# Attention layer of a four-layer graph kernel: its projection in plain fp32 instead of three products of halves, with new orders of work on all engines

### What is the reference?

```python
h = relu(layernorm(x)); x = x + L0(h, adj)   # 8 heads of 32: tanh(adj * Xc Xp^T) Xp, relu
h = relu(layernorm(x)); x = x + L1(h, adj)   # L (h W + b), L = D^-1/2 (A + I) D^-1/2
h = relu(layernorm(x)); x = x + L2(h, adj)   # the layer changed here
h = relu(layernorm(x)); x = x + L3(h, adj)   # three graph convolutions, 256 -> 256 each
# L2: x is 128 nodes x 256 per graph
Wh = einsum('bsi,io->bso', h, W)             # 256 -> 256: the projection of the change
e = leaky_relu(Wh @ a[:256] + swapaxes(Wh @ a[256:], 1, 2), 0.2)
out = elu(einsum('bst,bto->bso', softmax(where(adj > 0.5, e, -9e15), axis=1), Wh))
```

### What was edited?

The attention layer's projection is made in plain fp32 for all graphs (ATT_HALVES is empty), so a graph has 2 plain products where it had 6 of fp32r. ScalarE's relu then writes the full fp32 tile `hT`. The splits of the attention weights (`att_hi` on ScalarE, `att_lo` on GpSimd) and the lo part of each graph's rows (`relu2_lo` on VectorE, 8 steps) no longer run, as their entries have left START. The second layer stays in halves (GCN_HALVES holds all streams). Nearly all other numbers of START are new, and with them the order of the steps on all engines.

```diff
@@ START @@
...
-    gcn_hi=(15.51,),
-    gcn_lo=(16.18,),
-    att_cols=(17.4,),
-    att_hi=(25.38,),
-    att_lo=(32.13,),
-    degrees=(14.46, 21.58, 21.25, 23.62),
-    adj_mask=(14.78, 34.18, 21.07, 23.05),
-    lap_b=(28.51, 23.32, 30.48, 12.9),
-    relu2=(34.6, 40.62, 44.39, 41.24, 43.81, 53.3, 53.9, 49.06),
-    relu2_lo=(35.26, 41.03, 45.73, 41.66, 44.34, 53.74, 54.4, 50.02),
-    wh=(36.4, 41.93, 47.19, 42.66, 45.48, 55.74, 55.01, 50.7),
-    normalise3=(48.52, 51.11, 58.42, 54.91, 60.91, 67.39, 64.17, 62.12),
-    ah=(49.4, 51.87, 59.13, 56.47, 62.33, 68.85, 65.09, 63.21),
-    conv3=(69.29, 65.54, 78.87, 75.22, 83.77, 83.33, 81.03, 82.9),
-    residual3=(70.24, 66.39, 79.51, 75.86, 84.4, 83.97, 81.67, 83.54),
...
+    gcn_hi=(19.21,),
+    gcn_lo=(24.22,),
+    att_cols=(17.91,),
+    degrees=(17.58, 16.61, 17.26, 16.93),
+    adj_mask=(16.41, 46.25, 22.46, 44.47),
+    lap_b=(10.28, 19.92, 11.78, 26.3),
+    relu2=(35.92, 39.45, 45.03, 42.76, 43.29, 52.07, 54.09, 49.74),
+    wh=(36.75, 39.91, 45.82, 43.2, 44.57, 52.54, 55.25, 50.18),
+    normalise3=(48.61, 50.04, 57.54, 55.92, 61.75, 68.56, 65.31, 61.26),
+    ah=(49.26, 51.4, 58.85, 57.01, 62.56, 69.42, 66.14, 62.01),
+    conv3=(66.48, 69.3, 79.73, 78.65, 83.08, 82.44, 80.16, 82.33),
+    residual3=(72.89, 80.72, 81.4, 81.06, 84.01, 83.58, 81.74, 83.15),
...
@@ -143,8 +140,12 @@
     LAST = STREAMS - 1
 
 
+    GCN_HALVES = (0, 1, 2, 3)
+    ATT_HALVES = ()
     SUPPORT2_HALVES = (0, 1, 2)
     SUPPORT3_HALVES = (0, 1, 2)
+
+    in_halves = {1: GCN_HALVES, 2: ATT_HALVES}
 
     WARM_UPS = 11
     EPS = 1e-5
@@ -466,9 +467,10 @@
 
             def chunks_out(l):
                 def step(q):
+                    s = q // PAIR
+                    to = hT_r[s][0] if s in in_halves[l] else hT[s]
                     act.wait_ge(s_hT_ps[l], nth(f"transpose{l}", q))
-                    nc.scalar.activation(chunks_of(hT_r[q // PAIR][0], q), bank_chunks(q),
-                                         ACT.Relu).then_inc(s_hT_hi[l], 1)
+                    nc.scalar.activation(chunks_of(to, q), bank_chunks(q), ACT.Relu).then_inc(s_hT_hi[l], 1)
                 return step
 
             def square(l):
@@ -775,6 +777,11 @@
                 for k in range(KC):
                     last = mm_halves(o, cut(srcT, ALL, k, part(q % PAIR, N)), cut(w, ALL, k, ALL),
                                      k == 0, k == KC - 1)
+                return last
+
+            def by_nodes_whole(o, q, w, srcT):
+                for k in range(KC):
+                    last = mm(o, srcT[:, k, part(q % PAIR, N)], w[:, k, :], k == 0, k == KC - 1)
                 return last
 
             def by_graphT(o, q, f, src):
@@ -885,9 +892,16 @@
                 last.then_inc(s_att_ps, 1)
 
             def gcn(q):
-                pe.wait_ge(s_w_lo["gcn"], 1)
-                pe.wait_ge(s_hT_lo[1], nth("relu1_lo", q))
-                by_nodes(bank_of(q)[:, 0:D], q, Wg_r, hT_r[q // PAIR]).then_inc(s_gcn_ps, 1)
+                s = q // PAIR
+                if s in GCN_HALVES:
+                    pe.wait_ge(s_w_lo["gcn"], 1)
+                    pe.wait_ge(s_hT_lo[1], nth("relu1_lo", q))
+                    last = by_nodes(bank_of(q)[:, 0:D], q, Wg_r, hT_r[s])
+                else:
+                    pe.wait_ge(s_w_gcn, 16)
+                    pe.wait_ge(s_hT_hi[1], nth("relu1", q))
+                    last = by_nodes_whole(bank_of(q)[:, 0:D], q, Wg_sb, hT[s])
+                last.then_inc(s_gcn_ps, 1)
 
             def laplacian(q):
                 s, g = divmod(q, PAIR)
@@ -896,9 +910,16 @@
                 mm(bank_of(q)[:, 0:D], lapT[s][:, part(g, N)], u[s][:, part(g, D)]).then_inc(s_lap_ps, 1)
 
             def att_project(q):
-                pe.wait_ge(s_w_lo["att"], 1)
-                pe.wait_ge(s_hT_lo[2], nth("relu2_lo", q))
-                by_nodes(bank_of(q)[:, 0:D + 2], q, Wa_r, hT_r[q // PAIR]).then_inc(s_wh_ps, 1)
+                s = q // PAIR
+                if s in ATT_HALVES:
+                    pe.wait_ge(s_w_lo["att"], 1)
+                    pe.wait_ge(s_hT_lo[2], nth("relu2_lo", q))
+                    last = by_nodes(bank_of(q)[:, 0:D + 2], q, Wa_r, hT_r[s])
+                else:
+                    pe.wait_ge(s_wa, 2 * KC)
+                    pe.wait_ge(s_hT_hi[2], nth("relu2", q))
+                    last = by_nodes_whole(bank_of(q)[:, 0:D + 2], q, Wa_sb, hT[s])
+                last.then_inc(s_wh_ps, 1)
 
             def spread_sources(q):
                 s, g = divmod(q, PAIR)
@@ -933,9 +954,7 @@
                     else:
                         pe.wait_ge(s_w_convs[l + 1], 16)
                         pe.wait_ge(s_conv[l], nth(f"conv{l + 1}_out", s))
-                        for k in range(KC):
-                            last = mm(bank_of(q)[:, 0:D], hT[s][:, k, part(g, N)], Wc_sb[l + 1][:, k, :], k == 0,
-                                      k == KC - 1)
+                        last = by_nodes_whole(bank_of(q)[:, 0:D], q, Wc_sb[l + 1], hT[s])
                     last.then_inc(s_sup_ps[l], 1)
                 return step
```

More of the change, by code:

```diff
@@ L6 @@
 START = dict(
-    heads_hi=(7.41,),
-    heads_lo=(9.66,),
-    gcn_hi=(15.51,),
-    gcn_lo=(16.18,),
-    att_cols=(17.4,),
-    att_hi=(25.38,),
-    att_lo=(32.13,),
[L14 to L42, removed]
-    degrees=(14.46, 21.58, 21.25, 23.62),
-    lap_a=(22.37, 26.98, 31.18, 25.26),
-    adj_mask=(14.78, 34.18, 21.07, 23.05),
-    lap_b=(28.51, 23.32, 30.48, 12.9),
-    lap_c=(29.32, 29.9, 35.43, 27.93),
@@ L48 @@
[L48 to L64, removed]
@@ L65 @@
-    transpose2=(33.99, 40.19, 43.61, 40.41, 43.39, 52.31, 52.77, 48.64),
-    relu2=(34.6, 40.62, 44.39, 41.24, 43.81, 53.3, 53.9, 49.06),
-    relu2_lo=(35.26, 41.03, 45.73, 41.66, 44.34, 53.74, 54.4, 50.02),
-    wh=(36.4, 41.93, 47.19, 42.66, 45.48, 55.74, 55.01, 50.7),
[L69 to L79, removed]
@@ L80 @@
-    stats3=(45.34, 48.77, 55.91, 52.34, 57.91, 65.52, 61.97, 59.18),
-    variance3=(46.73, 49.49, 56.77, 53.34, 58.64, 65.97, 62.75, 60.13),
-    scale3=(47.17, 49.7, 56.98, 53.55, 59.12, 66.18, 62.97, 60.35),
-    normalise3=(48.52, 51.11, 58.42, 54.91, 60.91, 67.39, 64.17, 62.12),
-    residual2_bias=(67.31, 64.1, 68.01, 70.11, 69.41, 70.81, 64.82, 68.71),
-    ah=(49.4, 51.87, 59.13, 56.47, 62.33, 68.85, 65.09, 63.21),
-    ah_out=(50.04, 52.51, 59.78, 57.47, 64.94, 69.5, 65.74, 63.86),
-    ah_lo=(52.67, 53.0, 60.22, 59.52, 67.08, 69.91, 66.75, 66.06),
@@ L88 @@
[L88 to L98, removed]
@@ L99 @@
-    support3_out=(67.89, 64.68, 77.56, 74.71, 83.11, 82.39, 80.37, 81.23),
-    conv3=(69.29, 65.54, 78.87, 75.22, 83.77, 83.33, 81.03, 82.9),
-    residual3=(70.24, 66.39, 79.51, 75.86, 84.4, 83.97, 81.67, 83.54),
-    store=(170.71, 166.85, 179.97, 176.32, 184.9, 184.45, 182.13, 184.0),
+    heads_hi=(7.11,),
+    heads_lo=(11.32,),
+    gcn_hi=(19.21,),
+    gcn_lo=(24.22,),
+    att_cols=(17.91,),
+    conv1_w_hi=(19.72,),
+    conv1_w_lo=(20.61,),
+    conv2_w_hi=(21.19,),
+    conv2_w_lo=(28.95,),
@@ new lines @@
+    conv3_w_hi=(24.79,),
+    conv3_w_lo=(30.28,),
+    bias_less_one=(31.52,),
+    stats0=(3.14, 3.66, 6.38, 6.05, 8.42, 8.09, 11.94, 10.8),
+    variance0=(3.6, 4.12, 6.83, 6.7, 8.87, 8.94, 13.41, 11.26),
+    scale0=(3.86, 4.77),
+    normalise0=(4.71, 5.63, 9.0, 9.3, 10.5, 10.21, 16.11, 14.68),
+    scale0p=(None, 7.09, 9.2, 13.67),
+    transpose0g=(5.18, 6.09),
+    relu0g=(5.88, 6.57),
+    project0g=(7.11, 8.31),
+    project_out=(9.48, 15.67, 17.33, 24.08),
+    transform=(10.36, 16.96, 20.36, 25.11),
@@ new lines @@
+    transform_out=(11.53, 18.13, 21.71, 26.38),
+    to_nodes=(13.11, 19.83, 27.96, 28.49),
+    nodes_out=(13.95, 20.71, 29.01, 29.49),
+    scores=(12.18, 18.79, 23.07, 27.03),
+    mask_scores0=(13.48, 21.33, 25.56, 29.51),
+    tanh0=(14.72, 23.14, 27.12, 31.65),
+    mask_scores1=(14.98, 20.2, 24.43, 28.38),
+    tanh1=(16.38, 22.19, 28.07, 29.97),
+    attend=(17.5, 24.25, 29.66, 32.96),
+    attend_out=(20.24, 25.41, 30.91, 34.32),
+    back=(20.9, 26.29, 31.56, 35.61),
+    residual0=(22.66, 23.7, 27.78, 27.11, 32.51, 33.11, 37.78, 36.43),
@@ new lines @@
+    degrees=(17.58, 16.61, 17.26, 16.93),
+    lap_a=(21.98, 18.87, 17.74, 26.99),
+    adj_mask=(16.41, 46.25, 22.46, 44.47),
+    lap_b=(10.28, 19.92, 11.78, 26.3),
+    lap_c=(23.02, 23.6, 25.73, 38.4),
+    transpose0=(None, 9.77, 10.97, 16.57),
+    relu0=(None, 10.46, 12.01, 18.61),
+    relu0_lo=(None, 12.26, 12.84, 19.33),
+    project=(None, 13.64, 15.05, 21.66),
+    normalise1=(23.12, 24.16, 31.02, 28.12, 33.45, 34.04, 39.09, 37.52),
+    square1=(25.89, 32.6, 33.26, 36.19, 35.06, 35.46, 40.5, 40.1),
@@ new lines @@
+    scale1=(27.92, 33.19, 34.29, 37.49, 35.65, 39.81, 43.01, 40.72),
+    transpose1=(25.75, 30.78, 32.04, 30.95, 33.94, 40.45, 39.49, 38.32),
+    relu1=(26.86, 31.39, 33.0, 33.66, 34.8, 43.02, 41.85, 39.19),
+    relu1_lo=(27.45, 31.8, 33.71, 34.68, 35.21, 45.59, 42.46, 39.6),
```

(44 more changed lines are left out.)

### What does the profiler show before the change?

The page is one execution under the profiler, slowest core; times in us unless marked ns, Lnnn a source line. Parts: engine busy times, 40 slices in busy tenths (PEclk is TensorE's granted clock), DMA queues, the critical chain, the costliest instruction groups (busy, mean ns, idle before and its releaser), DMA issues.

```text
span 95.8 us, 2259 instructions; the slowest of 8 cores (92.7 to 95.8 us)
## 1 busy us (share of the span) xinstructions
PE 86.2 (90%) x778; PEld 76.4 (80%) x778; DVE 71.5 (75%) x208; ACT 65.7 (69%) x177; POOL 52.6 (55%) x122
## 2 busy tenths in 40 slices
PE   5965988999977798969999999899999999999980
PEld 5954967978965685758998898697998999999960
DVE  0255886996999999999999899897899715411640
ACT  6014064999966999948898798998997467338330
POOL 3232543040976999577688868586979894000000
PEclk9999589999999999999999999999999999999999
DMA  2989989910000000000000000000000101010114
GB/s 57 154 178 316 276 213 262 312 47 0 10 0 0 3 0 7 0 3 0 0 7 0 0 0 0 0 3 7 0 0 0 52 3 62 3 48 6 55 55 164
DMA packets 6155, 5.52 MB, mean 58 GB/s; under 512 B 640, under 2 KB 5376, under 8 KB 6144
## 3 DMA queue, kind: packets, MB, share of 16 engines
q1 hardware_dynamic: 6144, 5.38, 21.0%
HBM read 4.33 MB, written 1.05 MB: 56 GB/s over the span
## 4 chain that ended last, share of the span: by engine, by line
PE 43%; DVE 18%; ACT 13%; POOL 10%; DMA 7%; issue 5%; SPq 1%; DVEq 0%; POOLq 0%; ACTq 0%
PE bank L758 24%; PE score_ps L758 16%; DMA Wp_sb<-w_heads 7%; POOL rstd L386 5%; DVE scores_sb L661 4%; DVE xn L632 3%; DVE mask L652 3%; ACT u L542 2%; POOL rstd L383 2%; DVE x_res L671 2%; ACT wh L523 2%; ACT squared L478 1%; DVE x_out L740 1%; POOL rstd L397 1%; ACT xn L485 1%
## 5 line engine op out<-in xcount | busy, mean ns | idle before, releaser
L661 DVE TENSOR_TENSOR scores_sb<-score_ps,adjT 128x1024 f32<-128x1024 f32 x8 | 9.6, 1214 | 0.9 <-PE score_ps L758 0.9
L386 POOL TENSOR_TENSOR rstd<-rstd,minus_half 128x1 f32<-128x1 f32 x16 | 9.4, 589 | 1.3
L512 ACT ACTIVATE scores_sb<-scores_sb 128x1024 f32<-128x1024 f32 x8 | 8.3, 1056 | 1.2 <-DVE scores_sb L661 1.1
L478 ACT ACTIVATE squared<-xn 128x256 f32<-128x256 f32 x16 | 6.6, 415 | 2.6 <-DVE xn L632 2.6
L599 DVE BATCH_NORM_STATS2 stats<-x_in 128x6 f32<-128x256 f32 x8 | 3.3, 422 | 5.5 <-DMA x_in<-x 5.5
L632 DVE TENSOR_SCALAR xn<-x_res,sums 128x256 f32<-128x256 f32 x16 | 6.7, 422 | 0.1
L359 POOL TENSOR_TENSOR W_r_lo<-W_sb,W_r_hi 128x512 fp32r<-128x512 f32 x3 | 3.9, 1305 | 4.8 <-ACT W_r_hi L455 4.8
L485 ACT ACTIVATE xn<-x_res,shift,rstd 128x256 f32<-128x256 f32 x8 | 4.8, 599 | 1.6 <-POOL shift L400 1.6
L758 PE MATMUL score_ps<-zeros 128*128 128x128 f32 x22 | 5.0, 424 | 1.0 <-POOL zeros L345 1.0
L562 ACT ACTIVATE u<-score_ps 128x256 f32<-128x256 f32 x8 | 3.0, 380 | 4.0 <-PE score_ps L758 4.0
L438 POOL TENSOR_TENSOR x_res<-x_res,b_sb 128x256 f32<-128x256 f32 x8 | 5.7, 746 | 0.1
(11 more groups left out here) (181 smaller groups left out, 342.1 us busy)
## 6 DMA issues: line engine op xcount, KB each, us to landing
out_x<-x_out SPq DMA_DIRECT2D x8, 128.0 KB, 1.8
x_in<-x SPq DMA_DIRECT2D x3, 256.0 KB, 6.4
W_sb<-w_conv SPq DMA_DIRECT2D x3, 256.0 KB, 7.0
adjT<-adj_t SPq DMA_DIRECT2D x4, 128.0 KB, 6.2
adj_in<-adj SPq DMA_DIRECT2D x4, 128.0 KB, 5.2
x_in<-x SPq DMA_DIRECT2D x2, 128.0 KB, 3.1
Wp_sb<-w_heads SPq DMA_DIRECT2D x1, 256.0 KB, 6.5
Wg_sb<-w_gcn SPq DMA_DIRECT2D x1, 256.0 KB, 5.0
```

Source lines behind the costliest of these rows:

```text
L386: nc.gpsimd.tensor_tensor(inv_std, inv_std, minus_half[:, 0:1], ALU.pow).then_inc(s_rstd[l], 1)
L478: nc.scalar.activation(squared[s][:, g, :], xn[s][:, g, :], ACT.Square, scale=1.0 / D, accum_out=squares[s][:, g:g + 1]).then_inc(s_square ...
L512: nc.scalar.activation(t, t, ACT.Tanh).then_inc(s_tanh[i], 1)
L661: nc.vector.tensor_tensor(scores_sb[s % SCORE_BUFFERS][:, part(i, HALF), :].rearrange("p r (c n) -> p (r c) n", n=PN), score_ps[:, part(i, ...
```

### What were the times without the change?

| | |
|---|---|
| three executions | 97.45, 96.16, 97.20 us; median 97.2 us |
| profiled execution | span of its slowest core 95.8 us (the eight cores: 92.7 to 95.8 us); its own time is not listed apart from the three |
| TensorE matmul busy | 86.2 us, 90% of the span |
| TensorE weight load busy | 76.4 us, 80% |
| VectorE busy | 71.5 us, 75% |
| ScalarE busy | 65.7 us, 69% |
| GpSimd busy | 52.6 us, 55% |
| chain that ended last | PE 43%, DVE 18%, ACT 13%, POOL 10%, DMA 7%, issue 5% |

### What was expected?

It took VectorE to set the end before 50 us and increasingly TensorE after. From 97.2 us it took 1.1 (VectorE's relief) and 0.7 (waits), added 0.8 (TensorE's work): 96.2 us; predicted 96.3 us, between 94.6 and 98.3 us.

### What happened to the run time?

Faster: a run takes 3.4% less time than it did.

| | before | after |
|---|---|---|
| executions, beside each other on one chip | median 97.16 us (96.16 to 97.45, 4 executions) | median 93.42 us (93.2 to 94.55, 4 executions) |
| ratio | 1 | 0.966, 95% interval 0.958 to 0.974 |
| profiled execution | span 95.8 us | time 93.2 us, span 91.3 us |

The kernel became 3.4% faster. The prediction had 96.3 us in a range from 94.6 to 98.3 us. Some executions of every kernel are slower, with cores at a lower granted clock; ratios and intervals leave these out.

What follows compares the result with a forecast made beforehand.

Steps and rivals of the forecast that it cites:

- VectorE sets the end before 50 us: Claimed that VectorE, busy 9.82 of 10 us from 40 us, sets the end before 50 us, then increasingly TensorE.
- The new order takes a wait out, 0.7 us: Claimed the new order may remove waits such as the 1.29 us mask in the chain at 40 us; counted 0.7 us gain.
- One GpSimd step of 1.3 us less: The change removes one GpSimd step of 1.3 us; listed among the removed work, with no term in the sum.
- The eight remainder steps count a third, 1.1 us: Eight removed VectorE steps, 3.3 us in all; only the third before 50 us brings TensorE work earlier, 1.1 us gain.
- TensorE's extra work, 1.2 us in all and 0.8 us on the path: Plain products add 0.15 us per graph on TensorE; the five to six graphs projected after 48 us cost 0.8 us.
- The other side, about 99 us: TensorE limits from 45 us, VectorE's relief buys nothing, 1.2 us is paid, an early step awaits a load; slower by over 2%: 0.13.

### Why was the prediction wrong?

The prediction forecast 96.3 us, from 97.2 - 1.1 - 0.7 + 0.8 = 96.2 us, where 93.42 us were measured (ratio 0.966). The direction was right, the size was about a quarter of the real one, and the time fell below the range.

**The main cause.** In the kernel before, VectorE steps that read and write SBUF alone were held up behind GpSimd's splits of weights in the first 41 us: three of four masks took 1.19 to 1.38 us in place of 0.28 us, a centring step 1.11 in place of 0.35 us. In the kernel after all four masks take 0.28 us. That this sets the time is shown from both sides: with nothing but three masks moved to a time at which GpSimd is idle, the kernel before went to 0.980 of its time (94.16 us beside 96.03 us); with two masks of the kernel after put back beside GpSimd steps, its ratio went from 0.966 to 0.991. The whole new order, with the projection left in halves, gave 0.985.

**The second part** is the plain projection, 1.9% in the old order (0.981) and again in the new one (0.985 to 0.966), but by two ways. In the old order it is the two splits of the attention weights that a plain projection does not need: with the splits put back the ratio was 1.000, with ScalarE's alone 0.991. GpSimd's had held up two VectorE steps by 1.9 us; ScalarE's stood 0.5 us before the first layer's attention result. In the new order the splits do not explain it. With the projection in halves again, splits included, the masks and, on seven of eight cores, the centring steps stayed as short as in the kernel after, the last residual of the first layer started at the same time (39.9 beside 40.0 us), and the 1.3 us by which VectorE's last step came later arose behind it. There the projection's remainder steps and products lie; they were not taken apart in that order.

**VectorE sets the end before 50 us: right as far as it was tested.** Delays of VectorE before 41 us reach the end nearly in full. With only the masks moved the last masking of scores started 1.3 us earlier (median of the cores), the last residual of the first layer 2.2 us earlier and VectorE's last step 2.0 us earlier.

**The new order takes a wait out, 0.7 us: this step failed, by a cause left unseen.** The prediction saw one mask of 1.29 us in the chain of waits at 40 us, gave no reason for its length and counted 0.7 us. It did not ask why the same step of the same shape takes 0.28 us elsewhere. There were three, 3.1 us in all, with other steps held beside them; moving the three alone is worth 2.0%, 1.9 us, and the whole new order with the projection in halves 1.5%, 1.4 us.

**One GpSimd step of 1.3 us less: listed and then left out of the sum without a reason.** In the old order it is worth 0.9%, and acts through VectorE. ScalarE's split of 0.62 us was not named at all, and is worth about as much there by the times, half as much by VectorE's last step. In the new order neither shows by the first layer's last residual.

**The eight remainder steps count a third, 1.1 us: too much in the old order, open in the new one.** They are 3.3 us of VectorE in the rows, and the prediction took those before 50 us for a part of the path because VectorE was busy for 9.82 of 10 us there. With the products left in halves and only these steps left out of the kernel before, the time was 96.46 us beside 96.37 us, and the span of a core at full clock 93.54 us beside 93.84 us: 0.3 us. In the new order they lie in the stretch in which the plain projection gained its 1.3 us, so there the 1.1 us may be near the truth.

**TensorE's extra work, 1.2 us in all and 0.8 us on the path: the size nearly right, the price too high.** One graph's projection takes 0.91 us in place of 0.71 us, 1.6 us for eight. (The rows of 0.71 and 0.43 us that it was worked out from are of the second layer, 256 columns wide and not 258, and served as well: the projection's own six took 0.72 us.) In the old order, with remainder steps left out of both, plain products took 93.78 us (span of a core at full clock) where fp32r products took 93.54 us: some 0.2 us. So TensorE was hardly the limit in the stretch of the projections (43 to 64 us), though its matmuls count as busy for 9.88 of 10 us there; the records of matmuls overlap, which can hide short gaps. That gaps took up the work is inferred and was not measured by itself.

**The other side, about 99 us: did not come.** The first masking of scores did start 0.8 us later in the new order (14.9 against 14.1 us, medians of the cores), but the last one 2.3 us earlier (31.4 against 33.7 us).

With the measured sizes the sum is 97.2 us less 1.9% for the plain projection and 1.5% for the order, 93.9 us, near the 93.42 us measured. The prediction had 0.3 us (-1.1 + 0.8) and 0.7 us in their place. What remains open is what in the new order makes the plain projection's gain after 41 us: there the last residual of the first layer starts 1.5 us earlier than before and the last step 3.1 us, while in every run in the old order the whole gain is there by the first of these.

### What carries over to other kernels?

List the durations of one step of one shape, and if the longest is several times the shortest, lay the other engines' timelines beside it: in this kernel every mask or centring step that was longer than its shortest and ended together with a wide step of GpSimd was waiting for it. Where a schedule is worked out from durations, such pairs must be priced or kept apart, since a GpSimd step can cost VectorE its own length though neither engine waits on a semaphore. Measure a part of a change in the order in which it will run: the plain projection was worth 1.9% in both orders, but through different steps. Before the relief of a busy engine is counted, ask which of its steps the next wait hangs on; here, in the old order, 3.3 us of one kind were worth 0.3 us and 3.1 us of another 1.9 us.

### What did the runs show of the hardware?

- The hold is not seen as idle time: the held instruction counts as busy, from its start to 0.14 to 0.16 us after the end of GpSimd's step (217 of 217 masks and centring steps beside a split or `lapT<-adjT`). So VectorE's busy time of 9.82 of every 10 us from 30 to 50 us held 1.9 us of waiting in two steps alone.
- The width of GpSimd's step matters. Its steps on `rstd` and `dinv`, 0.2 to 0.8 us long with one or two elements per partition, held up none of 562 masks and centring steps that started beside them.
- A single hold can make or avoid the next. With GpSimd's split of the attention weights gone, VectorE came to the mask at 37.00 us, 0.25 us before the GpSimd step that had held it, and the mask took 0.29 us. With the masks moved, other steps were held instead (the centring steps took 8.1 us in place of 6.7 us).
- The Trainium skill, page "VectorE: DVE Perf Modes", section "Mode 2×_2P — use both read ports for one tensor", states that a step with one tensor input in SBUF reads it through both read ports and that one with an operand in PSUM can't. The trace agrees as far as it goes: the mask of 256 elements takes 0.28 us and a remainder step of 256 elements from PSUM 0.41 us, and of these two only the first is held. Two SBUF inputs are held as well: `a_products` took 1.03 us in place of 0.41 us.
- The granted clock of TensorE differed between the cores of one execution. In the profiled execution of the kernel before, core 1 had 0.87 of full speed from 10 to 20 us, a mixture of the two levels of 2.4 and 1.2 GHz, and a span of 95.8 us, where the median of all cores was 94.25 us. After, the slowest core had 1.00 there and 91.3 us, with a median of 91.05 us. So of the 4.5 us between the two slowest spans some 3.2 us are the kernel's.
